# Sigmoid attention in a four-layer forward pass: the causal mask as a minimum on the tanh weights instead of mask products on TensorE

**Profiler page.** One profiled execution on the slowest core, in us unless ns is written; L12 is line 12 of the kernel. 1 busy time (PEld: TensorE's weight loads), 2 busy tenths in 40 slices (PEclk: granted clock), 3 DMA queues, 4 the chain that ended last, 5 costly groups with the idle time before them and its releaser, 6 DMA issues.

```text
span 1902.6 us, 34189 instructions
## 1 busy us (share of the span) xinstructions
PE 1564.3 (82%) x12532; PEld 1160.9 (61%) x12532; DVE 1043.9 (55%) x2878; ACT 714.9 (38%) x1275; POOL 303.7 (16%) x585
## 2 busy tenths in 40 slices
PE   5999999980466149899999999748999799999977
PEld 3666666660366126565656565436666599998667
DVE  4677777724244335555555555483444366665766
ACT  0344443321122113332333333435767455554332
POOL 0000010004322620000000000140111111111333
PEclk7999999955799656867686867687999899999989
DMA  9000000000111100000000000000000000000001
GB/s 312 25 1 1 2 2 1 2 1 28 48 45 45 45 9 1 1 1 1 1 1 1 1 1 1 1 1 1 2 2 2 1 1 2 2 2 2 1 12 34
DMA packets 32884, 30.45 MB, mean 16 GB/s; under 512 B 4736, under 2 KB 29520, under 8 KB 32080
## 3 DMA queue, kind: packets, MB, share of 16 engines
q1 hardware_dynamic: 30672, 24.08, 4.0%
q0 software_dynamic: 2048, 4.20, 0.7%
HBM read 18.05 MB, written 10.22 MB: 15 GB/s over the span
## 4 chain that ended last, share of the span: by engine, by line
PE 67%; DVE 14%; issue 5%; POOL 5%; ACT 4%; DMA 3%; SPq 1%; POOLq 0%; DVEq 0%; ACTq 0%
PE S L368 11%; PE O L1627 6%; PE O L438 6%; PE S L354 4%; PE A L342 4%; PE S L357 4%; PE A L323 3%; PE A L343 3%; ACT probs L652 3%; DMA xin<-moe_rows 3%; DVE nm L842 3%; PE O L442 3%; DVE nm L839 2%; PE O L2042 2%; PE O L396 2%
## 5 line engine op out<-in xcount | busy, mean ns | idle before, releaser
L652 ACT ACTIVATE probs<-S 128x1024 f32<-128x1024 f32 x288 | 291.1, 1026 | 249.4 <-PE S L368 243.8
L839 DVE TENSOR_REDUCE nm<-S 128x4 f32<-128x1024 f32 x128 | 150.5, 1215 | 104.2 <-PE S L368 104.0
L171 POOL TENSOR_TENSOR ve<-mv,eps 128x2 f32<-128x2 f32 x112 | 26.0, 232 | 1110.9 <-DVE mv L163 1110.9
L1695 ACT ACTIVATE probs<-S,eb 128x256 f32<-128x256 f32 x256 | 107.7, 473 | 118.6 <-PE S L1611 118.6
L438 PE MATMUL O<-probs,V 128*32 128x256 f32 x1536 | 135.7, 429 | 4.8 <-ACT probs L652 3.4
L1627 PE MATMUL O<-ew,probs 128*128 128x128 f32 x1024 | 138.6, 278 | 0.3 <-ACT probs L1695 0.2
L659 ACT COPY OT<-O 128x512 f32<-128x512 f32 x96 | 56.3, 587 | 209.0 <-PE O L442 209.0
L368 PEld LDWEIGHTS S<-QM,KS 32*128 32x128 f32 x1024 | 88.7, 227 | 72.5 <-issue 72.5
L342 PE MATMUL A<-hi,spread 128*128 128x256 f32 x384 | 120.2, 340 | 15.1 <-DVE lo L818 9.0
L368 PE MATMUL S<-QM,KS 32*128 32x256 f32 (+1 forms) x1024 | 129.3, 358 | 0.0
L1627 PEld LDWEIGHTS O<-ew,probs 128*128 128x128 f32 x1024 | 125.5, 192 | 5.2 <-ACT probs L1695 3.5
(11 more groups left out here) (328 smaller groups left out, 3334.6 us busy)
## 6 DMA issues: line engine op xcount, KB each, us to landing
ew<-in_w SPq DMA_DIRECT2D x2, 2048.0 KB
moe_rows<-zeros SPq DMA_DIRECT2D x1, 2944.0 KB, 13.2
xin<-moe_rows SPq DMA_DIRECT2D x23, 128.0 KB, 2.3
ew<-in_w SPq DMA_DIRECT2D x2, 1024.0 KB
out<-X SPq DMA_DIRECT2D x16, 128.0 KB, 1.8
moe_made<-ctx_sb SPq DMA_DIRECT2D x12, 128.0 KB, 1.9
moe_made<-ctxT SPq DMA_DIRECT2D x11, 128.0 KB, 1.8
probs<-in_spread SPq DMA_DIRECT2D x1, 1024.0 KB, 4.9
```

Source lines behind the costliest of these rows:

```text
L652: act.activation(c.probs[:, n].rearrange("p b g l -> p b (g l)"), c.S[:, n % 2], ACT.Exp if soft else ACT.Tanh, scale=self.scale).then_inc ...
L839: dve.tensor_reduce(c.nm[:, 1, 2 * pr:2 * pr + 2, 2 * u:2 * u + 2], slot.rearrange("p b (g k) -> p b g k", g=2), AX.X, ALU.max, negate=Tru ...
L1695: act.activation(w["h"][:, x % 2, j], c.S[:, x % 2, bank, col:col + L], ACT.Relu, bias=w["b1"][:, x * self.NJ + j:x * self.NJ + j + 1]).th ...
```

**Timings so far.**

- time, median of 3: 1913.97 us (1908.39 to 1917.0)
- span of the profiled execution (first to last instruction): 1902.6 us
- mean granted TensorE clock in it: 0.844
- busy: TensorE / VectorE / ScalarE / GpSimd: 1564.3 / 1043.9 / 714.9 / 303.7 us
- sigmoid attention phase in the trace: from about 1284 to 1505 us
- mask products `S<-mask_k,ident_b` of 256 columns, all phases: x384, 87.7 us busy, mean 317 ns

**Task.**

```python
def _L2_attn_ref(x, bv_q, bv_k, bv_v):
    H, HD = (N_HEADS, HEAD_DIM)
    SCALE = HEAD_DIM ** (-0.5)
    ...
    Q = x_h * jnp.sign(bv_q)
    K = x_h * jnp.sign(bv_k)
    V = x_h * jnp.sign(bv_v)
    scores = jnp.einsum('bqhd,bkhd->bhqk', Q, K) * SCALE
    causal = jnp.tril(jnp.ones((T, T), dtype=bool))
    attn = jnp.where(causal, jax.nn.sigmoid(scores * 4.0), 0.0)
    out = jnp.einsum('bhqk,bkhd->bqhd', attn, V)
...
x = _layernorm(x + _L2_attn_ref(x, L2_attn_bv_q, L2_attn_bv_k, L2_attn_bv_v), axis=-1)
```

**Modification.** In the sigmoid phase no mask products are made, and the score products start their slots. A tile `cap` is made once: 1 where a weight is allowed and -1 where it is masked. After each tanh VectorE takes the minimum of the diagonal tiles and `cap`, in place (tanh is then -1, and the sigmoid weight 0, where masked): 512 elements for each partition in four slots, 1024 in two. The weighted products wait for the minimum instead of the tanh. The softmax phases keep the mask products.

```diff
--- before.py
+++ after.py
@@ -92,6 +92,7 @@
         self.mask_f = sb("mask_f", [P, 2, P])
         self.mask_q = sb("mask_q", [P, P], BF16)
         self.mask_k = sb("mask_k", [P, P], BF16)
+        self.cap = sb("cap", [P, P])
         self.ones = sb("ones", [P, P])
         self.eps = sb("eps", [P, T])
         self.minus_half = sb("minus_half", [P, T])
@@ -196,7 +197,7 @@
         ev = dict(xin=1, xt_ps=1, xt=1, v_ps=1, v=T, hi=1, lo=1, qst_ps=1, qs=1, kst_ps=1, ks=1,
                   p2=6, probs=6, pv=2, ot=2, ctx_ps=1, ctx=2, out_ps=1, xres=1, **LN_EVENTS)
         if kind == "sigmoid":
-            ev.update(rot=2, add=1)
+            ev.update(rot=2, add=1, causal=6)
         else:
             ev.update(proj_ps=2, t12=4, rot=1, p1=6, rmax=6, mhi=1, m=1, mx_ps=2, qm=2,
                       rinv=2, ctxt_ps=1, ctxt=1)
@@ -348,7 +349,7 @@
 
 
 
-            for b in range(2):
+            for b in range(2 if soft else 0):
                 out = slot[:, b].rearrange("p (g t k) -> p g t k", g=2, t=2)
                 if u < 2:
                     pe.matmul(out[:, :, diagonal, :], c.ident_b[:], mask[:].unsqueeze(1).broadcast_to((P, 2, P)),
@@ -366,7 +367,7 @@
                     g = 2 * u + n if u < 2 else n
                     right = rhs[rows, g, :] if u < 2 else rhs[rows, g, tile * P:(tile + 1) * P]
                     mm = pe.matmul(slot[:, b, n * width:(n + 1) * width], lhs[rows, g, tile * P:(tile + 1) * P], right,
-                                   start=False, stop=True, skip_group_check=True)
+                                   start=not soft, stop=True, skip_group_check=True)
             return mm
 
         def pass1(s, par, n):
@@ -420,7 +421,10 @@
 
         def weighted(s, par, pr, has_front=True):
 
-            pe.wait_ge(e["probs"].sem, e["probs"].at(s, 3 * pr + 3))
+            if soft:
+                pe.wait_ge(e["probs"].sem, e["probs"].at(s, 3 * pr + 3))
+            else:
+                pe.wait_ge(e["causal"].sem, e["causal"].at(s, 3 * pr + 3))
             if begun(s - 1):
                 pe.wait_ge(e["ot"].sem, e["ot"].at(s - 1, pr + 1))
             if pr == 0:
@@ -967,18 +971,36 @@
             if has_front:
                 q_copy(k + 1, 1 - par)
 
+        def causal(s, n):
+            dve.wait_ge(e["probs"].sem, e["probs"].at(s, n + 1))
+            if n % 3 < 2:
+                tiles = c.probs[:, n].rearrange("p b (g t) l -> p (b g) t l", t=2)[:, :, 0]
+                cap = c.cap[:].unsqueeze(1).broadcast_to((P, G, P))
+            else:
+                tiles = c.probs[:, n].rearrange("p b g l -> p (b g) l")
+                cap = c.cap[:].unsqueeze(1).broadcast_to((P, 2 * G, P))
+            dve.tensor_tensor(tiles, tiles, cap, ALU.min).then_inc(e["causal"].sem, 1)
+
         def sigmoid_step(k, par, has_tail, has_front):
             if has_front:
                 rotate(k + 1)
+            causal(k, 0)
             if has_tail:
                 context(k - 1)
             if has_front:
                 round_lo(k + 1)
+            causal(k, 1)
+            causal(k, 2)
+            if has_front:
                 q_copy(k + 1, 1 - par)
                 v_copy(k + 1, 1 - par)
+            causal(k, 3)
             if has_tail:
                 residual(k - 1)
+            causal(k, 4)
+            if has_tail:
                 norm_write(c, e, dve, k - 1)
+            causal(k, 5)
 
         pipeline(dve, front, {"rope": rope_step, "latent": latent_step, "sigmoid": sigmoid_step}[kind], tail)
 
@@ -2382,7 +2404,7 @@
                   ("l1", Attention(c, "latent1", "latent", 1, w1)), ("l1", ChannelMix(c, "mix1", wm)),
                   ("l2", Attention(c, "sigmoid2", "sigmoid", None, w2)), ("moe2", Experts(c, "moe2", 2, moe[2])),
                   ("l3", LinearAttention(c, "linear3", w3)), ("l3", Mlp(c, "mlp3", w4, out))]
-        N_MADE = 27
+        N_MADE = 28
         zeroed = c.sem("rows_zeroed")
 
         phases[0][1].rest = loaded["x"], 16 * len(loads["x"])
@@ -2466,6 +2488,7 @@
             dve.tensor_copy(c.ident_b[:], c.ident[:]).then_inc(made, 1)
             dve.tensor_copy(c.mask_q[:], c.mask_f[:, 0]).then_inc(made, 1)
             dve.tensor_copy(c.mask_k[:], c.mask_f[:, 1]).then_inc(made, 1)
+            dve.tensor_scalar(c.cap[:], c.mask_f[:, 1], 1.0, -1.0, ALU.add, ALU.max).then_inc(made, 1)
             dve.tensor_copy(c.spread[:].rearrange("p a g l -> p (a g l)"), raw_spread).then_inc(made, 1)
             for n in range(len(phases)):
                 if n == 5:
```

**Predicted.** TensorE bounded the sigmoid phase before; after the change VectorE's chain would set 14.4 us a sequence against 12.79. Over 15 overlapped sequences, 1.4 to 1.6 us each gives some 23 us: 1937 us, range 1920 to 1952.

**After the run.** New time over old: 1.0291, so slower.

The changed kernel took 1972.42 us in the median of 4 runs (1959.1 to 1980.19) against 1915.49 us of the kernel before (1908.39 to 1918.5): a ratio of 1.0291, 95% interval [1.0244, 1.0338]. It is slower by about 57 us, where 23 us were forecast. The profiled execution has a span of 1978.4 us at a mean granted clock of 0.809, against 1902.6 us at 0.844. It is the slowest of the four executions, and the profiled one of the kernel before was faster than its timed ones, so that the two spans differ by 76 us and the medians by 57.

What follows compares the result with a forecast made beforehand.

Steps and rivals of the forecast that it cites:

- TensorE bounded the phase before: Sigmoid phase before the change: TensorE is the bound, 38.85 of 40 us busy at clock 1.00, 12.79 us a sequence.
- What the removed mask products were worth: Mask products on TensorE: about 1.65 us a sequence on the chain; the saving falls into waits, otherwise up to 26 us off.
- The price of a minimum: VectorE, six minimums a sequence: 0.68 us for each of four small, 1.2 us for each of two large, 5.1 us together.
- VectorE's chain gives 14.4 us a period: Sigmoid phase: from one sequence's weighted products through VectorE's work to the next weighted products takes 14.4 us against 12.79.
- the sum: Sigmoid phase: step times added from the end of the last weighted products, with 1.2 us for POOL's rstd, total 14.4 us.
- the granted clock should stay high, since 11 us of TensorE's work remain in 14: TensorE in the changed sigmoid phase: clock stays high, with 11 us of work in 14; no time added for clock loss.
- a wait of about 3 us in one piece: TensorE's longest wait in a sequence, ahead of the second weighted products: about 3 us.
- A low clock costs nothing where TensorE has slack: Sigmoid phase, unstated: VectorE alone sets the 14.4 us period, with nothing added for TensorE's clock.

**Why the prediction was wrong: the chain was summed rightly, the clock was not.**

The main cause of the measured outcome: in each sequence TensorE now stands for 2.3 us in the mean (nine waits between 1340 and 1500 us, the longest 2.9) while VectorE works through a chain to the last of the six minimums, and behind that wait TensorE's granted clock is at 0.50, where it had been at 1.00 or near it. With the clock kept, VectorE's chain gives the 23 us that were forecast. The sigmoid phase grew by 65.7 us in the profiled executions (223.4 to 289.1). With ten spare products in the wait, and nothing else different but where TensorE waits, the clock stayed at 1.00 through the middle of the phase, which took 247.9 us: in these executions 41 us came from the clock and 24.5 us from VectorE's chain. In whole runs the change cost a ratio of 1.0291 [1.0244, 1.0338], or 57 us in the medians, and with the spare products 1.015 [1.0099, 1.02], or 23 us.

- **TensorE bounded the phase before.** Right: 38.85 of 40 us busy at a clock of 1.00, a period of 12.79 us from one sequence to the next.
- **What the removed mask products were worth.** About 1.65 us a sequence lay on the chain, and the prediction held that the saving would fall into waits. Right: with neither masks nor minimums the kernel was 9 us faster (ratio 0.9953 [0.993, 0.9976]) and not 26, and with both the masks and the minimums it was no slower than the changed kernel (1.0235 [1.0159, 1.0311]).
- **The price of a minimum.** Estimated at 0.68 us for 512 elements of a partition and 1.2 us for 1024, measured at 682 and 1219 ns. That is 1.05 ns for each further element of a partition. The Trainium skill, "VectorE: DVE Perf Modes", section "Why `tensor_tensor` can't do 2×_2P or 4×", states that an operation with two tensors has no read port free to fetch two elements of one of them at once; the trace agrees, in that a minimum of 512 elements costs what the subtraction of two tensors of that size costs in the kernel before, 682 ns.
- **VectorE's chain gives 14.4 us a period.** Right, at full clock: with the spare products the period was 14.32 us at a clock of 1.00. The end of the chain that was named holds in the trace too: statistics, POOL, norm writes, sixth minimum, weighted products. Two details differ. From the statistics to the norm writes it took 1.5 us, where the sum had 1.2 for the rstd. And for 2.5 us ahead of the q copy the recorded chain runs through products of TensorE, beside the second and third minimum, which end 0.1 us ahead of the q copy. With the sixth minimum ahead of the norm writes the shortest period was 13.46 us, at a clock of 1.00.
- **The prediction held that "the granted clock should stay high, since 11 us of TensorE's work remain in 14".** This step failed, and with it the loss of clock was put at nothing in the sum. It took the busy share of a period for what keeps the clock, though the same text foresaw a wait of about 3 us in one piece. In the changed kernel the clock was 1.00 for the 9 us ahead of the wait, and 0.50 for the 9 us behind it. The Trainium skill, "TensorE: Matmul & The Clock Gate", section "HAM oscillation — how this bites in real kernels", describes this form of loss: a loop that waits once in each iteration, so that the work behind each wait starts at the low clock. The trace agrees: behind the wait of 2.52 us the clock was at 0.50, and two periods in succession took 15.72 and 19.63 us, where the loop at full clock takes 14.32.
- **A low clock costs nothing where TensorE has slack.** This was not said but lay in the sum, where VectorE alone set the period. At half clock the slack was gone: TensorE was busy for 9.00 of the 9.00 us behind the wait, VectorE for 3.83.

So the direction and VectorE's chain stood, and the size was too small by more than half, for the granted clock, which was taken to stay high, fell to 0.50 in or just behind each of the nine waits of TensorE between 1340 and 1500 us.

**What to carry to other kernels.**

When a change puts another engine's work between TensorE and its next products, sum the new chain at full clock, and then look for the longest single wait of TensorE that it makes: if that recurs in every iteration, price the products behind it at half clock as a case of its own. A high busy share over the period is no assurance (here 12.3 us of a period of 15.7). To tell the chain from the clock, fill the wait with products whose output is overwritten and compare; and a removed product saves time only as long as no other queue ends the same wait.

**What the runs showed of the hardware beyond what was expected.**

- Waits of 1.6 us in the mean (the sixth minimum moved ahead of the norm writes) still lost the clock in some periods: 19.49, 13.46 and 14.84 us in turn, at 0.62, 1.00 and 0.81. With spare products that left about 0.2 us of wait on TensorE's array, it stood at 1.00.
- The length of the wait alone doesn't order the runs. With the masks kept and the minimums added the waits were longer, 1.95 us in the mean, and the clock was 0.76, 0.92, 0.95 and 0.90 in four stretches of 40 us; with the sixth minimum moved it was 0.82, 0.74, 0.74 and 0.87 in the same four. What decides it stays open.
- The loss isn't the same in every period. The changed kernel alternated between 15.7 and 18.5 us for most of the phase, with one of 19.63, though every sequence runs the same instructions. Behind the wait that ended at 1405.5 us the clock was back at 1.00 by 1410; behind the one that ended at 1421.1 it was still at 0.50 at 1436.
- With neither masks nor minimums TensorE was busy for 36 of 40 us, and the clock still read 0.93 in one stretch and 0.99 in the next; the longest wait of TensorE listed between 1340 and 1470 us was 0.7 us.
- POOL's small addition ahead of the rstd (line 172) took 0.48 us where a minimum ran on VectorE beside it, and 0.19 us where none did; it lay on the chain, at 0.3 us a sequence. Why is not shown.
